# Two mixture-of-experts stages of a six-stage kernel: rows sorted by expert through memory, tiles unrolled, two tiles in flight

## The chip, the core and the metric

The kernel runs on one core of a Trainium2 chip. The core has TensorE (PE, matrix products; PEld is its loading of weights), VectorE (DVE), ScalarE (ACT), GpSimd (POOL), SyncE (SP, which here only starts transfers) and 16 DMA engines that move data between HBM and the on-chip memories SBUF and PSUM. The engines run side by side and wait for each other by semaphores. The metric is the device time of one execution in microseconds (us); three runs of the kernel before took 2529.08, 2535.51 and 2540.13 us, median 2535.51.

## The reference

Six blocks follow each other, each `x = x + block(layernorm(x))` on 8 x 64 = 512 rows of 512 numbers: A cross-attention, B a time-mixing block, C a mixture of experts, D a two-way cross-attention, E a state-space scan, F a second mixture of experts. The change is in C, F and D.

```
# C: 8 experts, two rounds; the second round reads the first one's output
gate_weights = softmax(x @ gate_W + gate_b);  topk_vals, topk_idx = top_k(gate_weights, 2)
boost = x
for i in range(2):
    eo = relu(boost @ W1[topk_idx[i]] + b1) @ W2[topk_idx[i]] + b2   # 512 -> 1024 -> 512
    outs.append(eo);  boost = boost + 0.5 * eo
return layer_norm(x + sum(topk_vals[i] * outs[i]), gamma, beta)

# F: 8 experts, both choices at once
h = x @ up_proj[e];  out_e = (silu(h[:512]) * h[512:]) @ down_proj[e]
out = sum over the row's two best experts of score * out_e
```

D projects x by three matrices (a fourth makes values) and attends with 1601 context rows of each of 8 batches in both directions: scores, softmax, weighted sum of context rows, then a gate.

## The kernel before

The six stages are written one after the other for each engine. Within a stage every engine has its own program, and the order of the work is the order in which the lines are written; there is no scheduler.

**Routed stages C and F.** A router gives each row its expert. Ranks within an expert (`ranks`, L649) place every row in a tile of 128 rows that belongs to one expert; 512 rows and 8 experts fill at most 11 tiles (`TILES_C`), and in F, where each row has two places, 15 (`TILES_F`). All tiles are run. C runs its 11 tiles twice. For each tile j (`tiles`, L678, and `step`, L733) TensorE does

- `products` (L698): 32 fp32 products 128x128 of the expert's up weights (2 MB) with the tile's rows, which stand transposed in `c_xg`;
- `gather(j + 1)` (L685): 32 fp16 products with a 0/1 matrix that VectorE makes (`gather_matrix`, L1868): they pick the next tile's rows out of all 512, split into an upper and a lower fp16 half;
- `scatter(j - 1)` (L708): 8 fp16 products with another 0/1 matrix that add the tile before to the sums of all 512 rows, which stay in four PSUM banks;
- `down_halves` (L719, stage C): 24 fp16 products 128x512, the down weights and the hidden rows each split in two halves; or `down` (L728, stage F): 4 fp32 products.

For C, ScalarE makes the upper half of the down weights (`hidden`, L1243: two instructions of 128x2048) and VectorE the lower half (L1945, two instructions), then the same for the hidden rows. `step` ends with a drain that frees the tile's weight slot. The weights of a tile are two transfers on SP's queue (`tile_weights`, L2213): a register load of the tile's expert, the up part as soon as the products of two tiles ago are done, the down part once the whole slot is free. Eight of the 11 and twelve of the 15 tiles run in hardware loops of two tiles.

**Between the rounds of C** VectorE takes the four sums out of PSUM, makes the second round's input, splits it into halves and makes the next 0/1 matrix.

**Stage D.** TensorE first makes all projections (four of 16 fp32 products 128x512 each, then the values), then for each batch b `turn_probs` (transposes of the probabilities of b - 1), `scores(b)` and `weigh_ctx(b - 1)`. Per batch SP loads 3.3 MB of transposed context (`load_keys`, into two buffers) and 3.3 MB of context rows (`load_rows`, into one buffer that stands where the first projection weights stood: its first load waits until all four projections are done).

Names: `ringS` is four PSUM banks that ScalarE empties, `ringV` four that VectorE empties; a product that fills a bank waits until its last content is emptied. `wbuf` holds two weight slots. Lines such as L412 and L1015 are helpers that several stages share.

Of the kernel before, what the change touches and what calls it, by code (L numbers as in the profile page):

```python
# [7 lines left out]
F32 = mybir.dt.float32  # L8
# [106 lines left out]
def perceiver_kernel(nc, t, stages="ABCDEF"):  # L115

    with ExitStack() as ctx:
# [109 lines left out]

        def half(n, c=None):

            v = ar.take(n // 2).bitcast(F16)  # L230
            return v if c is None else v.rearrange("p (c n) -> p c n", c=c)

        c_acc, c_res = ar.take(NT * D, NT), ar.take(NT * D, NT)
        c_hid = ar.take(8 * P, 8)
        c_h1, c_h2, c_e, c_rows = (ar.take(4 * P, 4) for _ in range(4))
        c_xg = ar.take(C * P, C)
        c_hi, c_lo = half(NT * D, NT), half(NT * D, NT)
        c_ohi, c_olo = half(D), half(D)
        c_sel = half(NT * P, NT)
        c_selT = half(N)  # L240
        c_const = ar.take(3 * P + 17)
        c_iota, c_before, c_all = (c_const[:, P * j:P * (j + 1)] for j in range(3))
        c_j, c_p = c_const[:, 3 * P:3 * P + 16], c_const[:, 3 * P + 16:3 * P + 17]
        c_rk = ar.take((NT + 1) * EXPERTS, NT + 1)
        c_diag = ar.take(NT * P, NT)
        c_bc = ar.take(2 * N, 2)
# [3 lines left out]
        c_wcol = ar.take(2)  # L250
# [3 lines left out]
        c_ohT = ar.take(N)  # L254
        c_b2 = ar.take(D)
        c_w2 = hi_lo(ar.take(8 * D), 8)
        c_hid16 = hi_lo(ar.take(8 * P), 8)
        c_sum, c_w, c_nmx = stat(4), stat(8), stat(4)
        c_tl, c_tend, c_tst, c_place = stat(8), stat(8), stat(8), stat(1)
        c_slot = stat(8).rearrange("p (k t) -> p k t", k=2)  # L260

# [13 lines left out]
        d_sel = ar.take(C * P, C)  # L275
# [3 lines left out]
        d_bqk = ar.take(N)[0:1]  # L279
        d_ones = ar.take(P)[0:1]  # L280
        d_upper = ar.take(D)[0:S]
        d_ctx = wbuf[:, 0, 0:2 * HALF_TILES * D].rearrange("p (h t n) -> p h t n", h=2, t=HALF_TILES)
# [76 lines left out]
        diag_made, split_made = sem("diag_made"), sem("split_made")  # L359
        gather_made, out_split, scattered = sem("gather_made"), sem("out_split"), sem("scattered")  # L360
        shifted = sem("shifted")
        relu_made = sem("relu_made")
        w2_hi, w2_split, hid_hi, hid_split = sem("w2_hi"), sem("w2_split"), sem("hid_hi"), sem("hid_split")
        tiles_known, wcol_made, hid_made = sem("tiles_known"), sem("wcol_made"), sem("hid_made")
# [3 lines left out]
        rows_in, rows_used = [sem("rows%d_in" % g) for g in range(4)], sem("rows_used")  # L368
        x_made, out_done = sem("x_made"), sem("out_done")
# [7 lines left out]
        def held(eng):  # L377
# [7 lines left out]
        SLOTS = ([("A", 0, 4), ("B", 1, 4), ("B", 2, 4), ("B", 3, 4)] + [("C", 4 + e, 2) for e in range(2 * TILES_C)]  # L385
                 + [("D", 26, 4), ("D", 27, 4), ("E", 28, 2)] + [("F", 29 + e, 2) for e in range(TILES_F)])
# [16 lines left out]
        def _(pe):  # L403
# [258 lines left out]
            diags = [0]  # L662

            def places_everywhere(ring):

                diags[0] += 1
                pe.wait_ge(diag_made, diags[0])
                bank = ring.claim(pe)
                for i in range(NT):
                    mm = nc.tensor.matmul(ps[:, bank, P * i:P * (i + 1)], c_all, c_diag[:, i, :], start=True, stop=True)  # L670
                ring.fill(mm)

            tiles_done = [0]

            def tiles(n_tiles, first_slot, up, down_chunks, w2_at, start_sums, gate=False, ahead=None):

                g0 = fillsS.n  # L680
                t0 = tiles_done[0]
                banks = [(fillsV.n + i) % 4 for i in range(NT)]
                pe.wait_ge(ringV.emptied, fillsV.n)
                start_sums(banks)

                def gather(j):
                    pe.wait_ge(gather_made, j + (t0 + 1))
                    bank = ringS.claim(pe)
                    for c in range(C):
                        for i in range(NT):  # L690
                            for m, rows_of in enumerate((c_hi, c_lo)):
                                mm = nc.tensor.matmul(ps[:, bank, P * c:P * (c + 1)], rows_of[:, i, P * c:P * (c + 1)],  # L692
                                                      c_sel[:, i, :], start=(i == 0 and m == 0),
                                                      stop=(i == NT - 1 and m == 1))
                    ringS.fill(mm)

                def products(j, k):

                    for half_of in range(2):
                        bank = ringS.claim(pe)  # L700
                        for f in range(4):
                            o = 4 * half_of + f
                            for c in range(C):
                                mm = nc.tensor.matmul(ps[:, bank, P * f:P * (f + 1)], up(k)[:, c, P * o:P * (o + 1)],  # L704
                                                      c_xg[:, c, :], start=(c == 0), stop=(c == C - 1))
                        ringS.fill(mm)

                def scatter(j, last=False):  # L708
                    pe.wait_ge(out_split, j + (t0 + 1))
                    for i in range(NT):  # L710
                        for m, part in enumerate((c_ohi, c_olo)):
                            mm = nc.tensor.matmul(ps[:, banks[i], :], c_selT[:, P * i:P * (i + 1)], part, start=False,  # L712
                                                  stop=(last and m == 1))
                        if last:
                            ringV.fill(mm)
                    if not last:
                        mm.then_inc(scattered, 1)

                def down_halves(j):  # L719

                    pe.wait_ge(w2_split, j * 2 + 2 * (t0 + 1))
                    pe.wait_ge(hid_split, j * 2 + 2 * (t0 + 1))
                    group(ringS, lambda b: ps[:, b, :],
                          [(c_hid16[m][:, f, :], c_w2[n][:, f, :]) for f in range(down_chunks)
                           for m, n in ((0, 0), (0, 1), (1, 0))])

                def down(j, k):
                    bank = ringS.claim(pe)  # L728
                    w2 = wbuf[:, k % 2, w2_at:w2_at + D * down_chunks].rearrange("p (c n) -> p c n", c=down_chunks)
                    for f in range(down_chunks):  # L730
                        mm = nc.tensor.matmul(ps[:, bank, :], c_hid[:, f, :], w2[:, f, :], start=(f == 0),  # L731
                                              stop=(f == down_chunks - 1))
                    ringS.fill(mm)  # L733

                def step(j, k, slot_count, first=False, last=False):
                    pe.wait_ge(slot_in[k % 2], slot_count)
                    if first:
                        pe.wait_ge(ringS.emptied, g0 + 1)
                    else:
                        pe.wait_ge(ringS.emptied, j * 4 + (g0 + (2 if ahead and last else 0)))  # L740
                    products(j, k)
                    if not last:
                        gather(j + 1)
                    if not first:
# [1690 lines left out]
```

## Time and profile before

| what | from the page and the answers |
|---|---|
| profiled execution | 2536.32 us, of which the span from first to last instruction 2534.5 us |
| median of three runs | 2535.51 us |
| mean granted TensorE clock | 0.925 of full speed |
| busy | PE 2217.5 us (87%), DVE 1344.2 (53%), ACT 899.8 (36%), POOL 603.7 (24%) |
| stage C, router's transposes to last sum | about 1174 to 1625 us |
| stage D | about 1628 to 1913 us |
| stage F | about 2256 us to the end |
| HBM | 265.75 MB read, 105 GB/s over the span |

Instructions are named as engine, line, operation, output<-input, shape and count. An fp32 product of TensorE appears as two instructions. Idle time before an instruction is put down to what ended it. A busy PE is not PE at its peak, and idle time on an engine that nobody waits for costs nothing.

### The profile page before, as it was taken

The numbers are of one execution on the slowest core, as the hardware profiler recorded it, in microseconds if no ns is written. First come the engines' busy times: TensorE is split into PE (matmuls) and PEld (weight loads), VectorE is DVE, ScalarE is ACT, GpSimd is POOL, SyncE is SP. The second block draws the span as 40 slices with busy tenths as digits, with TensorE's granted clock in tenths as the row PEclk, the third lists the DMA queues.
The fourth block names the chain that finished last, engine by engine and source line by source line (L and its number), as shares of the span: only waits on it lengthen the run. The fifth ranks groups of instructions, "written<-read, shape, count | busy, mean of one in ns | idle before, by whom it ended". The sixth has DMA issues, their size and how long they took to land.

```text
span 2534.5 us, 32912 instructions
## 1 busy us (share of the span) xinstructions
PE 2217.5 (87%) x12908; PEld 1291.4 (51%) x12908; DVE 1344.2 (53%) x2735; ACT 899.8 (36%) x1529; POOL 603.7 (24%) x236
## 2 busy tenths in 40 slices
PE   7989989898898967797999799799898687778998
PEld 3555555554555543344677577443343233246776
DVE  4545465454545569533354444404315879964554
ACT  3544453454535334110455355211113443411222
POOL 3353362534436200000000000000001179930000
PEclk9999999999999989897899899899998579988999
DMA  5022020201201040101664567617930000005553
GB/s 200 1 79 66 14 79 1 79 19 61 79 1 56 1 166 0 67 0 41 265 256 179 214 244 264 235 55 268 355 118 7 0 1 0 1 12 203 220 215 116
DMA packets 65081, 268.48 MB, mean 106 GB/s; under 512 B 5264, under 2 KB 36240, under 8 KB 51520
## 3 DMA queue, kind: packets, MB, share of 16 engines
q1 hardware_dynamic: 64960, 266.81, 28.9%
q8 instruction: 82, 1.34, 0.2%
q14 instruction: 39, 0.32, 0.0%
HBM read 265.75 MB, written 1.05 MB: 105 GB/s over the span
## 4 chain that ended last, share of the span: by engine, by line
PE 64%; DVE 10%; issue 7%; ACT 6%; POOL 6%; DMA 5%; SPq 1%; POOLq 0%; ACTq 0%; DVEq 0%
PE ps L412 33%; PE ps L704 11%; ACT arena L1085 3%; PE ps L692 3%; PE ps L712 2%; PE ps L502 2%; PE ps L731 2%; PE ps L490 2%; DMA arena<-in_ctxT 2%; DMA wbuf<-in_ctxT 2%; POOL arena L1439 2%; POOL arena L1450 2%; POOL arena L1398 2%; DVE arena L1566 1%; PE ps L884 1%
## 5 line engine op out<-in xcount | busy, mean ns | idle before, releaser
L412 PE MATMUL ps<-arena,wbuf 128*128 128x400 f16 (+2 forms) x1920 | 452.6, 389 | 18.0 <-issue 13.5
L412 PE MATMUL ps<-wbuf,arena 128*128 128x512 f16 (+2 forms) x1408 | 349.9, 405 | 5.2 <-DVE arena L1566 4.5
L412 PEld LDWEIGHTS ps<-arena,wbuf 128*128 128x128 f16 (+1 forms) x1920 | 218.0, 117 | 232.2 <-issue 129.1
L704 PE MATMUL ps<-arena,wbuf 128*128 128x128 f32 x2368 | 277.6, 279 | 20.6 <-issue 20.6
L704 PEld LDWEIGHTS ps<-arena,wbuf 128*128 128x128 f32 x2368 | 270.9, 194 | 41.9 <-issue 41.9
L1398 POOL TENSOR_TENSOR arena<-arena,cols 128x1601 f32<-128x1601 f32 x64 | 181.5, 2858 | 359.4 <-DVE small L1603 358.8
L1566 DVE SCALAR_TENSOR_TENSOR arena<-ps,arena 128x512 f16<-128x512 f32 (+2 forms) x236 | 140.2, 632 | 225.2 <-ACT arena L1038 225.2
L412 PEld LDWEIGHTS ps<-wbuf,arena 128*128 128x128 f16 (+2 forms) x1408 | 150.0, 110 | 191.6 <-issue 49.5
L1566 DVE SCALAR_TENSOR_TENSOR wbuf<-ps,wbuf 128x400 f16<-128x400 f32 (+3 forms) x256 | 138.8, 577 | 175.3 <-ACT wbuf L1038 174.1
L1038 ACT ACTIVATE wbuf<-ps 128x400 f16<-128x400 f32 (+3 forms) x256 | 122.4, 510 | 200.6 <-PE ps L412 196.0
L1015 ACT ACTIVATE arena<-ps 128x512 f32<-128x512 f32 (+1 forms) x116 | 75.0, 647 | 307.7 <-PE ps L412 106.5
L1038 ACT ACTIVATE arena<-ps 128x512 f16<-128x512 f32 (+2 forms) x236 | 117.9, 550 | 182.9 <-PE ps L412 182.7
L979 PE MATMUL ps<-arena,cols 128*128 128x512 f32 x256 | 132.7, 668 | 43.8 <-POOL arena L1450 35.2
L502 PE MATMUL ps<-cols,arena 128*128 128x128 f32 (+1 forms) x832 | 124.5, 308 | 48.8 <-ACT arena L1085 48.2
L1439 POOL TENSOR_TENSOR arena<-arena,wbuf 128x1024 f32<-128x1024 f32 x64 | 148.8, 2354 | 66.2 <-DVE arena L2159 63.2
L1467 POOL COPY arena<-arena 128x256 f32<-128x256 f32 x16 | 10.2, 671 | 640.5 <-DMA arena<-in_ctxT 548.9
L412 PE MATMUL ps<-arena 128*128 128x512 f16 (+3 forms) x592 | 148.8, 407 | 6.2 <-issue 5.6
L502 PEld LDWEIGHTS ps<-cols,arena 128*128 128x128 f32 (+1 forms) x832 | 109.7, 161 | 69.6 <-ACT arena L1085 57.8
L1596 DVE CUSTOM_DVE_ANT_0 arena<-ps,arena 128x400 f32<-128x400 f32 (+1 forms) x256 | 134.0, 569 | 11.5 <-PE ps L490 11.5
L1349 ACT ACTIVATE ps<-arena,small 128x512 f32<-128x512 f32 x128 | 83.1, 682 | 136.1 <-DVE arena L2185 117.6
L979 PEld LDWEIGHTS ps<-arena,cols 128*128 128x128 f32 x256 | 52.4, 212 | 123.1 <-issue 71.6
L1085 ACT ACTIVATE arena<-arena,small 128x1601 f32<-128x1601 f32 x64 | 103.9, 1624 | 30.3 <-DVE small L1603 30.3
(287 smaller groups left out, 3182.0 us busy)
## 6 DMA issues: line engine op xcount, KB each, us to landing
wbuf<-in_wC SPq DMA_DIRECT2D x22, 2052.0 KB, 7.3
wbuf<-in_wC SPq DMA_DIRECT2D x22, 2048.0 KB, 7.2
wbuf<-in_wF SPq DMA_DIRECT2D x15, 2048.0 KB, 7.7
wbuf<-in_ctx SPq DMA_DIRECT2D x48, 512.0 KB, 9.7
arena<-in_ctxT SPq DMA_DIRECT2D x24, 800.0 KB, 12.0
wbuf<-in_wF SPq DMA_DIRECT2D x15, 1024.0 KB, 5.0
wbuf<-in_wB SPq DMA_DIRECT2D x12, 1024.0 KB, 8.8
wbuf<-in_ctxT SPq DMA_DIRECT2D x14, 800.0 KB, 7.7
```

Of the source, the lines that this page charges most:

```text
L412: mm = nc.tensor.matmul(out(bank), a, b, start=(k == 0), stop=(k == len(pairs) - 1))
L502: mm = nc.tensor.transpose(ps[0:n, bank, P * j:P * (j + 1)], a_S[:, p % 2, P * kt:P * kt + n], ident)
L692: mm = nc.tensor.matmul(ps[:, bank, P * c:P * (c + 1)], rows_of[:, i, P * c:P * (c + 1)], c_sel[:, i, :], start=(i == 0 and m == 0), stop= ...
L704: mm = nc.tensor.matmul(ps[:, bank, P * f:P * (f + 1)], up(k)[:, c, P * o:P * (o + 1)], c_xg[:, c, :], start=(c == 0), stop=(c == C - 1))
L979: mm = nc.tensor.matmul(ps[:, Y_BANK, :], ident, e_hC[:, 2 * (j % 4) + n, :], start=(m == 0 and n == 0), stop=(m == STEPS - 1 and n == 1))
L1038: nc.scalar.activation(out, part(bank), ACT.Copy, scale=scale).then_inc(hi_made, 1)
L1085: nc.scalar.activation(a_S[:, p % 2, :], a_S[:, p % 2, :], ACT.Exp, bias=a_nm[:, p:p + 1], accum_out=a_rs[:, p:p + 1]).then_inc(probs_made, 1)
L1349: ins = nc.scalar.activation(ps[:, 2 * (j % 2) + n, :], e_de[:, c, :], ACT.Exp, scale=e_negA[:, a:a + 1])
L1398: nc.gpsimd.tensor_tensor(a_bias[:, p % 2, :], a_dist, col("slopes")[:, p:p + 1].broadcast_to([P, S2]), ALU.mult).then_inc(bias_made[p % 2 ...
L1439: nc.gpsimd.tensor_tensor(e_h[:, 2 * (j % 4):2 * (j % 4) + 2, :], dx, e_rows_of("B", j).rearrange("p (n k) -> p n k", n=2), ALU.mult).then ...
L1566: V.scalar_tensor_tensor(out=lo, in0=part(bank), scalar=scale, in1=hi, op0=ALU.mult, op1=ALU.subtract).then_inc(ring.emptied, 1)
L1596: ringV.empty(V.tensor_tensor_reduce(a_S[:, r, lo:hi], ps[:, bank, 0:hi - lo], a_bias[:, r, lo:hi], 1.0, -3e38, ALU.add, ALU.max, a_mx[:, ...
```

## The change

- **Rows are sorted through memory.** Two DRAM buffers `moe_in` and `moe_out` of 15 x 128 rows are added. VectorE turns the places into integer indices (`c_index`). GpSimd sends each 128 rows of the input to their places by one indirect transfer (`send`: 4 in each round of C, 8 in F). SP brings a sorted tile back with a plain transfer (`tile_load`, three buffers), TensorE turns it with 4 transposes (`rows_turned`). ScalarE writes each finished tile to `moe_out` by a transfer on its own queue; when all are out, GpSimd fetches 128 rows at a time (`fetch`: 4 per round of C, 8 in F) and VectorE adds them with their weights. The 0/1 matrices, `gather`, `scatter`, the fp16 split of the rows and `places_everywhere` go. The biases of C's second layer are added by separate products (`bias_rows`).
- **Two tiles in flight.** TensorE does the products of tile q + 1 and the transposes of q + 2 before the down product of q. Hidden halves are double-buffered. Loops are unrolled.
- **Weight loads.** Up and down parts have semaphores of their own and are freed separately. C's down load of tile q + 2 waits until the halves of tile q are split; F's waits until the down product of q is done. Each tile's loads stand on SP's queue as down (q + 2), up (q + 3), rows (q + 3). In stage A SP fills `moe_in` once with context rows, so that unused places hold numbers.
- **Stage D** starts `scores(0)` after two of its projections; the other two and the values stand between the batches, and keys and rows are loaded earlier.

```
+            def tiles(q0, n_tiles, down, early):            # TensorE; rows_turned: wait, 4 transposes
+                rows_turned(q0)
+                products(q0)
+                early()
+                rows_turned(q0 + 1)
+                end = q0 + n_tiles
+                for q in range(q0, end):
+                    if q + 1 < end:
+                        products(q + 1)
+                    if q + 2 < end:
+                        rows_turned(q + 2)
+                    down(q)
...
-                def gather(j):
...
-                            for m, rows_of in enumerate((c_hi, c_lo)):
-                                mm = nc.tensor.matmul(ps[:, bank, P * c:P * (c + 1)], rows_of[:, i, P * c:P * (c + 1)],
-                                                      c_sel[:, i, :], start=(i == 0 and m == 0),
...
+                def rows_out(q):                                # ScalarE
+                    if q >= 2:
+                        act.wait_ge(tile_out[q % 2], 16 * (q // 2))
+                    from_bank(c_rows[:, q % 2, :], whole, ACT.Copy, scale=scale)
+                    act.wait_ge(ringS.emptied, takes.off + takes.n)
+                    j = place_of(q)
+                    act.dma_start(moe_out[P * j:P * (j + 1), :], c_rows[:, q % 2, :]).then_inc(tile_out[q % 2], 16)
...
+                for q in range(q0, end):
+                    if q + 1 < end:
+                        hidden(q + 1)
+                    if q + 2 < end:
+                        rows_turned()
+                    rows_out(q)
+                    after(q)                                    # C: w2_upper(q + 1)
...
+            def send(src, i, n):                                # GpSimd
+                nc.gpsimd.indirect_dma_start(out=moe_in, out_offset=bass.IndirectOffsetOnAxis(ap=c_index[:, n:n + 1], axis=0),
+                                             in_=src[:, i, :], in_offset=None).then_inc(rows_sent, 16)
+            def fetch(n, n_tiles):
+                nc.gpsimd.indirect_dma_start(out=c_back[:, n, :], out_offset=None, in_=moe_out[0:P * n_tiles, :],
+                                             in_offset=bass.IndirectOffsetOnAxis(ap=c_index[:, n:n + 1], axis=0)) \
+                    .then_inc(rows_back[n], 16)
...
+                all_out(TILES_C - 1)                            # GpSimd, stage C, between the rounds
+                for i in range(NT):
+                    fetch(i, TILES_C)
+                pool.wait_ge(slots_made, 2)
+                for i in range(NT):
+                    pool.wait_ge(acc_made, i + 1)
+                    send(c_acc, i, NT + i)
...
+                def down(q):                                    # SP, stage F
+                    if q - 2 >= q0:
+                        sp.wait_ge(ringS.filled, fill_at["down", q - 2])
+                    down_load(q, t["wF"], 0, 6144)
...
+                for q in range(q0, q0 + TILES_F):
+                    if q + 2 < q0 + TILES_F:
+                        down(q + 2)
+                    if q + 3 < q0 + TILES_F:
+                        up(q + 3)
+                        tile_load(q + 3)
...
                 scores(0)                                       # TensorE, stage D
-                for b in range(1, B):
+                square(ringS, wk_c, hT)
+                pe.drain().then_inc(proj_used, 1)
+                turned_at = turn_probs(0)
+                scores(1)
+                all_emptied(ringS)
+                square(ringS, wq_s, d_kcT)
+                pe.drain().then_inc(slot_free, 1)
...
+                for b in range(2, B):
                     turned_at = turn_probs(b - 1)
                     scores(b)
+                    scores_back(b)
                     weigh_ctx(b - 1, turned_at)
+                    if b <= NT:
+                        to_rows(ringV, hT, wv_c, b - 1)
```

TensorE's order in stage C, one tile before (L704 products, L692 gather, L712 scatter, L412 down; L781 and L658 belong to the router of the second round):

```order
L781 MATMUL ps<-cols,arena 8x128 x4
L658 MATMUL ps<-arena 128x8 x14
L704 MATMUL ps<-arena,wbuf 128x128 x32
L692 MATMUL ps<-arena 128x128 x32
L712 MATMUL ps<-arena 128x512 x8
L412 MATMUL ps<-arena 128x512 x24
```

and the beginning of a round now (L730 `bias_rows`, L678 `rows_turned`, L693 products, L422 down):

```order
L730 MATMUL ps<-arena 128x512 x4
L678 MATMUL ps<-cols,arena 128x128 x4
L693 MATMUL ps<-arena,wbuf 128x128 x32
L678 MATMUL ps<-cols,arena 128x128 x4
L422 MATMUL ps<-arena 128x512 x24
```

Gather and scatter are gone, 4 transposes stand in their place, and the down product of a tile stands behind the products of the next.

SP's order in stage F for one tile before (L2224 loads the expert's number, L2217 starts a transfer of weights):

```order
L2224 ISA [waits scalar_bank_filled]
L2224 TENSOR_LOAD arena
L2224 ISA x2
L2217 ISA
L2217 DMA wbuf<-in_wF 128x4096
L2227 REGISTER_ALU
L2217 ISA [waits slot_free]
L2217 DMA wbuf<-in_wF 128x2048
```

and now (L2206, L2207 the down part of tile q + 2, L2199, L2200 the up part of q + 3, L2214 the sorted rows of q + 3):

```order
L2206 TENSOR_LOAD arena [waits scalar_bank_filled]
L2206 ISA x2
L2207 ISA
L2207 DMA wbuf<-in_wF 128x2048
L2199 TENSOR_LOAD arena [waits scalar_bank_filled]
L2199 ISA x2
L2200 ISA
L2200 DMA wbuf<-in_wF 128x4096
L2214 DMA arena<-moe_in 128x512 [waits scalar_bank_filled]
```

The up part moved behind the wait of the down part, and the tile's rows stand behind both.

GpSimd's order in stage C before (L1479 adds a vector to `x`):

```order
L1398 TENSOR_TENSOR arena<-arena,cols 128x1601 [waits row_max] x7
L1479 TENSOR_TENSOR x<-x,rows 128x512 [waits ln_rows]
L1479 TENSOR_TENSOR x<-x,rows 128x512 x3
L1467 COPY arena<-arena 128x4x64 [waits keys01_in,keys00_in]
L1467 COPY arena<-arena 128x4x64
```

and now (L1455 `send`, L1460 `fetch`, L1477 the former L1479):

```order
L1455 DMA moe_in<-hn,arena 1920x512 [waits slots_made,ln_rows,moe_in_set]
L1455 DMA moe_in<-hn,arena 1920x512 x3
L1477 TENSOR_TENSOR x<-x,rows 128x512 x4
L1460 DMA arena<-moe_out,arena 128x512 [waits odd_tile_out,even_tile_out]
L1460 DMA arena<-moe_out,arena 128x512 x3
L1455 DMA moe_in<-arena 1920x512 [waits acc_made,slots_made]
L1455 DMA moe_in<-arena 1920x512 [waits acc_made] x3
L1460 DMA arena<-moe_out,arena 128x512 [waits odd_tile_out,even_tile_out]
L1460 DMA arena<-moe_out,arena 128x512 x3
```

Sixteen indirect transfers were added to GpSimd's stage C; F has a like row of 8 and 8.

## Rows read from the trace of the kernel before

**Rows 1.** The page: chain that ended last, shares of the span.

```profile
PE 64%; DVE 10%; issue 7%; ACT 6%; POOL 6%; DMA 5%; SPq 1%; POOLq 0%; ACTq 0%; DVEq 0%
```

**Rows 2.** Windows: from:to, length, busy PE PEld DVE ACT POOL, PEclk, DMA share, GB/s.

```profile
1233.18:1266.75 33.57, 32.25 (x257) 24.09 (x257) 16.15 (x24) 17.58 (x32) 0.00 (x0) 1.00 0.66 251
2318.21:2497.07 178.86, 172.23 (x1345) 134.80 (x1345) 97.10 (x215) 41.92 (x72) 0.00 (x0) 1.00 0.58 214
1650.00:1689.00 39.00, 38.22 (x90) 16.59 (x88) 0.00 (x0) 6.93 (x11) 0.00 (x0) 1.00 0.00 0
1712.00:1740.00 28.00, 24.74 (x125) 11.02 (x124) 9.96 (x32) 3.37 (x9) 2.59 (x4) 0.94 0.47 163
1770.90:1843.30 72.40, 62.53 (x313) 24.30 (x312) 26.41 (x82) 8.17 (x21) 5.07 (x8) 1.00 1.02 352
```

**Rows 3.** Timeline of one tile in C: start, length, engine, instruction, [idle <-releaser].

```profile
1233.18 7.41 PE L704 MATMUL ps<-arena,wbuf 128*128 128x128 f32 x64 [0.56 <-issue]
1240.42 1.95 PE L692 MATMUL ps<-arena 128*128 128x128 f16 x32
1242.21 1.89 PE L712 MATMUL ps<-arena 128*128 128x512 f16 x8
1243.94 5.37 PE L412 MATMUL ps<-arena 128*128 128x512 f16 x24
1249.34 0.60 ACT L1219 ACTIVATE arena<-ps 128x512 f16<-128x512 f32 x1 [6.33 <-PE ps L412]
1250.31 3.71 ACT L1245 ACTIVATE arena<-wbuf 128x2048 f16<-128x2048 f32 x2
1252.37 4.49 DVE L1945 SCALAR_TENSOR_TENSOR arena<-wbuf,arena 128x2048 f16<-128x2048 f32 x2
```

**Rows 4.** One turn of seven transposes in D, from the timeline.

```profile
1770.07 0.98 PE L871 MATMUL ps<-cols,arena 128*128 128x128 f32 x7
```

**Rows 5.** SP: expert load; then C's transfers, all, and the first four alone.

```profile
L2224 SPq TENSOR_LOAD <-arena x37: 262/271/469, 1196.1 to 2489.8; - x37
L2217 SPq DMA_DIRECT2D wbuf<-in_wC x44: 332/337/1048, 1197.1 to 1577.9; - x44
DMA to landing us min/median/max: 7.1/14.8/21.1
```

**Rows 6.** Window in which C's first weights load; columns as in rows 2.

```profile
1205.00:1209.00 4.00, 4.00 (x6) 1.51 (x5) 0.00 (x0) 0.00 (x0) 0.00 (x0) 0.50 0.99 418
```

**Rows 7.** The page: transfers of F's weights, KB each, us to landing.

```profile
wbuf<-in_wF SPq DMA_DIRECT2D x15, 2048.0 KB, 7.7
wbuf<-in_wF SPq DMA_DIRECT2D x15, 1024.0 KB, 5.0
```

**Rows 8.** GpSimd passes: ns min/median/max, first and last start, form.

```profile
L1479 POOL TENSOR_TENSOR x<-x,rows x4: 1264/1266/1275, 1175.5 to 1179.2; 128x512 f32<-128x512 f32 x4
L1398 POOL TENSOR_TENSOR arena<-arena,cols x64: 2854/2857/2866, 45.2 to 887.6; 128x1601 f32<-128x1601 f32 x64
```

**Rows 9.** Timeline of C: places known, first products of each round, end.

```profile
1196.19 0.19 DVE L1852 TENSOR_REDUCE small<-arena 128x4 f32<-128x32 f32 x1
1215.29 9.11 PE L704 MATMUL ps<-arena,wbuf 128*128 128x128 f32 x64 [0.73 <-issue]
1426.28 9.41 PE L704 MATMUL ps<-arena,wbuf 128*128 128x128 f32 x64 [0.73 <-issue]
1615.53 2.47 DVE L1515 BATCH_NORM_STATS2 small<-arena 128x6 f32<-128x512 f32 x4
```

**Rows 10.** Timeline, the down product of a tile in F.

```profile
2343.65 3.60 PE L731 MATMUL ps<-wbuf,arena 128*128 128x512 f32 x8
```

**Rows 11.** Timeline of F: places known, first products, x written.

```profile
2277.47 0.18 DVE L1852 TENSOR_REDUCE small<-arena 128x4 f32<-128x32 f32 x1
2304.82 7.38 PE L704 MATMUL ps<-arena,wbuf 128*128 128x128 f32 x64 [0.73 <-issue]
2527.58 2.48 DVE L2023 COPY x<-ps 128x512 f32<-128x512 f32 x4 [0.70 <-PE ps L712]
```

More of the change, by code:

```diff
@@ L274, in perceiver_kernel @@
         d_PT = ar.take(HALF_TILES * P, HALF_TILES)
-        d_sel = ar.take(C * P, C)
+        d_sel = [ar.take(C * P, C) for _ in range(2)]
         d_P2 = ar.take(S)
@@ L703, in products @@
                             for c in range(C):
-                                mm = nc.tensor.matmul(ps[:, bank, P * f:P * (f + 1)], up(k)[:, c, P * o:P * (o + 1)],
+                                mm = nc.tensor.matmul(ps[:, bank, P * f:P * (f + 1)], up[:, c, P * o:P * (o + 1)],
                                                       c_xg[:, c, :], start=(c == 0), stop=(c == C - 1))
                         ringS.fill(mm)
[L708 to L744, printed above, removed]
-                        scatter(j - 1)
-                    if gate:
-                        pe.wait_ge(hid_made, j + 1)
-                        down(j, k)
-                    else:
-                        down_halves(j)
-                    pe.drain().then_inc(slot_free, 1)
@@ L753, in tiles @@
-                gather(0)
-                step(0, first_slot, filled_at[first_slot], first=True)
-                loops = (n_tiles - 3) // 2
-                with pe.Fori(0, loops, 1) as it:
-                    with fillsS.loop(it, 0, loops, 8):
-                        for m in range(2):
-                            k = first_slot + 1 + m
-                            step(it * 2 + (1 + m), k, it * 32 + filled_at[k])
-                for j in (n_tiles - 2, n_tiles - 1):
-                    if ahead and j == n_tiles - 2:
-                        ahead[0]()
-                    step(j, first_slot + j, filled_at[first_slot + j], last=(j == n_tiles - 1))
@@ L765, in tiles @@
[L765 to L769 removed]
+                    fill_at["up", q] = fillsS.n
+                rows_turned(q0)
[9 more added lines that the diff above has]
+                    down(q)
+                    fill_at["down", q] = fillsS.n
@@ L2020, in stage_f, with hidden @@
-                tiles(TILES_F, (0, 1), hidden, marks["tiles"][-1], weigh)
-                for i in range(NT):
-                    bank = ringV.take(dve)
-                    ringV.empty(V.tensor_copy(x[:, i, :], ps[:, bank, :]))
-                own()
+                ranked_rows()
+                places(TILES_F, (0, 1), 0)
+                def hidden(q):
+                    j = place_of(q)
+                    dve.wait_ge(ringS.emptied, fill_at["up", q] - 1)
+                    link(V.tensor_tensor(flat(c_e), flat(c_e), flat(c_h1), ALU.mult))
+                    dve.wait_ge(ringS.emptied, fill_at["up", q])
+                    V.tensor_tensor(c_hid[:, 4 * (j % 2):4 * (j % 2) + 4, :], c_e, c_h2, ALU.mult).then_inc(hid_made, 1)
@@ new lines, in stage_f @@
+                for q in range(2 * TILES_C, 2 * TILES_C + TILES_F):
+                    hidden(q)
+                back = 32 if "C" in stages else 16
+                for i in range(NT):
+                    for k in range(2):
+                        dve.wait_ge(rows_back[NT * k + i], back)
+                        link(V.scalar_tensor_tensor(out=x[:, i, :], in0=c_back[:, NT * k + i, :],
+                                                    scalar=c_w[:, 4 * k + i:4 * k + i + 1], in1=x[:, i, :],
+                                                    op0=ALU.mult, op1=ALU.add))
```

614 lines of the change are left out of this document (319 added, 295 removed).

## The prediction

> **What bounds the kernel now.** I read the chain of waits first: 64% of the span is TensorE, DMA has 5% and GpSimd 6% [rows 1]. Then the windows, one per changed stage. Two tiles of C take 33.57 us, of which PE is busy 32.25, at the full clock and with the DMA engines at 0.66; twelve tiles of F take 178.86 us, 14.9 each, PE busy 172.23 [rows 2]. So both are bound by TensorE and the weights are hidden. D has three different stretches: 39 us with DMA at 0 GB/s, though the context could be loading; 28 us with PE busy 24.74; and 72.4 us in which DMA is full (share 1.02, 352 GB/s) and PE is busy only 62.53. Last the timeline of one tile in C: products 7.41, gather 1.95, scatter 1.89, down 5.37, one behind the other [rows 3].
>
> **The change, C's tiles.** Gather and scatter go. Four transposes come: seven took 0.98 [rows 4], so 0.56. TensorE has 7.4 + 0.6 + 5.4 = 13.4 a tile instead of 16.8. Three other chains could be late; E is the end of a tile's down product.
>
> - The halves of the down weights have one buffer, so they are made behind E: ScalarE takes the rows out (0.60), issues their transfer (0.34, as SP's issue [rows 5]) and starts the upper half; VectorE's lower half ended 6.5 us after that start (1250.31 to 1256.86 [rows 3]). That is E + 7.5, then down 5.4: 12.9, just under TensorE's 13.4.
> - SP's down load of q + 2 waits for the halves of q, at E(q - 1) + 7.5. With a register load of 0.27 and an issue of 0.34 the batch down, up (2.1 MB each), rows and a tile going out (0.26 each), 4.72 MB, starts at E + 8.1. At 418 GB/s, which C's first loads had with the engines full [rows 6], it takes 11.3; 2.3 us of a landing do not depend on size (7.7 for 2 MB, 5.0 for 1 MB [rows 7]). The sorted rows of q + 3 stand last in it and land at E + 21.7. TensorE turns them in step q + 1, ahead of that step's down product: + 0.6 + 5.4 = 27.7 for two tiles. Pitch 13.9.
>
> I take 14.0 for C. The rows must not pass the weights for this: the first four transfers of C, issued together, landed after 7.1, 14.8 (median) and 21.1 us [rows 5], one after the other.
>
> **C's start, middle and end.** An indirect transfer is not in the trace. Its issue on GpSimd lies between 0.34 (SP's plain issue) and 2.86 (GpSimd's longest pass); I take 1.27, its pass over the same 128x512 tile [rows 8]. Landing 2.9: 2.3 + 0.6 for 256 KB. At the start the 4 sends lie beside the first weights (8.4 MB); these landed at 1199.2 + 21.1 = 1220.3, and sends and first rows (1.3 MB) push the turn to 1223.4. With cold transposes 1.1, a copy 0.6, cold products 9.1, biases 1.8 (half of F's down product [rows 10]) and the rest, E(0) = 1225.1 + 9.1 + 1.8 + 0.6 + 7.4 + 0.6 + 5.4 = 1250.0. The products start 10 us later than the 1215.29 of before [rows 9]. E(9) = 1250 + 9 x 14 = 1376; the last tile 13.1, its rows out 3.9, four fetches 5.1 + 2.9, one sum 0.7, a send 4.2, its tile back 3.2, turned 1.7: products of round two at 1410.8 (before 1426.28). Then E = 1433.9, nine pitches 1559.9, last tile 1572.9, out 3.9, fetches 8.0, sum and statistics 1.3: 1586.1 against 1618.0 (1615.53 + 2.47). **C: -31.9.**
>
> **F.** Here the wait moved. Down (q + 2), up (q + 3) and rows (q + 3) stand on SP behind E(q): issued from E + 0.6, 1 + 2.1 + 0.26 and 0.26 out = 3.67 MB, 8.8 us, + 2.3: the rows land at E + 11.7. TensorE, whose products (q + 2) ended at E + 7.4, waits for them; transposes 0.6 and down 3.6 [rows 10]: pitch 15.9, where TensorE alone has 11.6. Before: 14.9. So the removed gather and scatter are paid back with 1.0 a tile. Start: places known at 2278.3, weights, sends and rows together 8.7 MB: 2301.6, up to 2303.9 if rows land after the sends, turn 1.7, products 2305.6 (before 2304.82 [rows 11]); clock cold, so 9.1 + 0.6 + 7.4 + 0.6 + 3.6: E = 2326.9. Twelve pitches: 2517.7, two tiles of TensorE alone 14.6, out 3.9, eight fetches 10.2 + 2.9, sum 0.7: 2550.0 against 2530.06 (2527.58 + 2.48). **F: +19.9.**
>
> **D.** The amount of products is the same. Removable is PE's idle time while it waits for context: 72.4 - 62.53 = 9.9 and 28.0 - 24.74 = 3.3 [rows 2], if the loads use the 39 us at 0 GB/s. I take **-12**; bounds -16 and +5 (a projection that stands in a batch holds up the softmax behind it). The fill of `moe_in` in A lies beside a stage that waits for other things, 0, at worst its 3.9 MB at 352 GB/s, 11 us.
>
> The first rule to weigh is on transfers issued by GpSimd. The trace has none; the nearest rows are plain ones, with 2.3 us that do not depend on size and an issue of 0.34 on SP. The Trainium skill, "DMA: Bandwidth & Descriptors", Anatomy of one DMA — SWDGE (gpsimd) path, gives about 2.0 us plus bytes/436e3 for such a transfer, 2.6 for 256 KB, with no more than that for its generation; with 17 transfers on the path generated in 0.6 instead of 1.27 my sum would be 11 us lower, about 2500, an estimate; the trace of before can't show it.
>
> **Sum.** -31.9 + 19.9 - 12 = -24.0; 2536.3 (the profiled execution, 0.8 over the median shown) becomes 2512.3, as a median **2511**. Of the 17 issues on the path (5 in C's middle, 4 at its end, 8 at F's), 0.34 each would give 2495, 2.86 each 2538. D's ends give 2507 and 2528.
>
> **Rivals.**
>
> - *The indirect transfers are dear* (the other side). If each holds GpSimd 4 us, the 17 on the path cost 46 more: 2557. It decides from 2.7 us (24/17 over 1.27: no gain), and is slower by 0.5% from 3.5. For it: a scatter of rows is 128 addresses, and GpSimd needed 2.86 for one plain pass. Against it: it moves no data itself. 10%.
> - *The memory gives less.* If batches run at the 352 GB/s of D [rows 2] and not at 418, C's batch takes 13.4, pitch 15.0; F's 10.4, pitch 17.5; 18 x 1.0 + 12 x 1.6 + 6 at the starts = 43: 2554. For it: batches mix transfers of rows of 2 KB with weights, and reads with writes. Against: the weights are the same transfers as in rows 6. 12%. The Trainium skill, "DMA: Bandwidth & Descriptors", its first table, states about 358 GB/s as the limit of HBM per core, which would make this rival the rule; the 418 of this trace is above it.
> - *The sorted rows pass the weights.* Then both stages are bound by TensorE: C 13.4, F 11.6, so 18 x 0.6 + 12 x 4.3 = 62 less: 2449. Against it: the four loads that landed in order. 8%.
> - *The change of D does nothing*: its idle time is only moved, since the context of 8 batches still takes its time at 352 GB/s. 2523; 12%.
>
> **How the numbers follow.** My forecast has 58%, with its own range from 2488 to 2532 (bounds of issue time and D); the rivals as above. A measurement of this kernel can't tell less than about 0.5% (12.7 us) from no change, so faster is under 2522.8 and slower over 2548.2. Faster: three quarters of the forecast, the passing rows, half of D's rival and a tenth of the others, 0.60. Slower: most of the two dear rivals, 0.16. Same: 0.24. The range leaves out the passing rows below and the far half of the dear rivals above: 2470 to 2548.
>
> **What would show it.** Right: a pitch of C near 14 and of F near 15.9, in both PE waiting ahead of the four transposes for rows from `moe_in`; C shorter by some 32, F longer by 20; round two's products some 16 us earlier; D's 39 empty us filled. Wrong: F's pitch near 11.6 (rows pass), GpSimd's indirect issues over 2.7 us, DMA at 352 GB/s in the tile loops, C's pitch set by the halves of the down weights with DMA idle, or more idle time of PE in D than 13 us.

## The result, and the profile after

The changed kernel took 2559.87 us, median of four runs (2557.74 to 2561.6), against 2535.49: a ratio of 1.0099, with a 95% interval of 1.0084 to 1.0114. It is 1% slower. Forecast were 2511 us, a gain of 1%, and a range from 2470 to 2548.

The profiled execution has a span of 2555.9 us (before 2534.5). In both traces VectorE's statistics ahead of a layer norm mark the borders of the stages (the start of the last one; for D and E, of the group of four):

| stretch | before | after | difference | forecast |
|---|---|---|---|---|
| A and B, to 1171.86 / 1170.54 | 1171.9 | 1170.5 | -1.3 | 0 |
| C, to 1624.54 / 1612.57 | 452.7 | 442.0 | -10.7 | -31.9 |
| D, to 1912.07 / 1884.14 | 287.5 | 271.6 | -16.0 | -12 |
| E, to 2253.66 / 2224.01 | 341.6 | 339.9 | -1.7 | 0 |
| F, to the end of the span | 280.8 | 331.9 | +51.1 | +19.9 |

So the signs of all three stages came as forecast; F is 31 us worse than its term, C 21 worse, D 4 better.

The page of the kernel after: the shares of the chain, which stand against [rows 1]; the group of transposes of sorted rows (busy and mean ns of one, then idle time of TensorE just before them); then, from the list of all transfers, the one that brings these rows (count, KB, median us from issue to landing).

```profile
PE 52%; DMA 13%; DVE 10%; issue 8%; ACT 7%; POOL 7%; SPq 2%; ACTq 0%; POOLq 0%; DVEq 0%
...
L678 PE MATMUL ps<-cols,arena 128*128 128x128 f32 x148 | 30.0, 337 | 146.1 <-DMA arena<-moe_in 130.4
...
arena<-moe_in SPq DMA_DIRECT2D x37, 256.0 KB, 9.7
```

TensorE has 12 points less of the chain and DMA 8 more. Of 146.1 us in which TensorE stood idle ahead of the transposes, the rows from `moe_in` ended 130.4. A transfer of 256 KB takes 9.7 us to land where it stands behind weights; the fastest of the 37 took 2.7.

The windows of the tile loops (columns as in [rows 2]): nine tiles of C in each round, twelve of F, then in F one wait for the rows, what follows it, and a stretch that begins inside the wait.

```profile
1252.36:1384.27 131.91, 119.72 (x825) 90.22 (x823) 52.10 (x36) 74.07 (x125) 0.00 (x0) 0.97 0.78 304
1446.00:1573.10 127.10, 116.41 (x824) 89.41 (x823) 52.10 (x36) 74.08 (x125) 0.00 (x0) 1.00 0.78 303
2299.90:2520.10 220.20, 160.74 (x915) 121.86 (x914) 16.61 (x24) 34.52 (x60) 0.00 (x0) 0.84 0.52 201
2307.05:2311.68 4.63, 0.01 (x1) 0.01 (x1) 0.69 (x1) 0.60 (x1) 0.00 (x0) 0.81 0.81 340
2311.68:2318.20 6.52, 6.52 (x14) 3.29 (x15) 0.00 (x0) 0.60 (x1) 0.00 (x0) 0.61 0.01 3
2310.00:2316.00 6.00, 4.33 (x9) 2.27 (x10) 0.00 (x0) 0.60 (x1) 0.00 (x0) 0.50 0.14 52
```

F has 18.35 us a tile (220.2 / 12) where before had 14.9 [rows 2], and the granted clock is 0.84 over the loop. PE's busy time went down by only 11.5 us against the same twelve tiles before, although gather and scatter are gone. The last three rows show why: in a wait of 4.63 us the clock falls, and the 6.5 us behind it run at 0.61 of full speed, with DMA at 0.01, so no transfer disturbs them. From 2310 to 2316 us the clock is 0.50, the lower of its two levels. C has 14.66 and 14.12 us a tile.

One tile of F, from the timeline (SPq are SP's issues: down, up, rows):

```profile
2299.74 7.31 PE L693 MATMUL ps<-arena,wbuf 128*128 128x128 f32 x64
...
2300.66 0.35 SPq L2207 DMA_DIRECT2D wbuf<-in_wF  x1
2301.79 0.34 SPq L2200 DMA_DIRECT2D wbuf<-in_wF  x1
2302.18 0.77 SPq L2214 DMA_DIRECT2D arena<-moe_in  x1
2311.68 1.12 PE L678 MATMUL ps<-cols,arena 128*128 128x128 f32 x4 [4.63 <-DMA arena<-moe_in]
...
2312.58 5.65 PE L422 MATMUL ps<-wbuf,arena 128*128 128x512 f32 x8
```

The rows land at 2311.7, 11.8 us after the end of the last down product at 2299.9. The four transposes then take 1.12 (a warm turn is 0.60) and the down product 5.65, against 3.60 in [rows 10].

### The profile page after: what moved, and what is told of

Same layout as the page of the kernel before. It is cut to its first block, busy times and chain, and to the rows that moved or that the text cites. A ratio compares the mean times of both kernels' runs of the same rounds, so it can differ in the third digit from the quotient of the medians.

```text
span 2555.9 us, 29040 instructions
## 1 busy us (share of the span) xinstructions
PE 2110.1 (83%) x11520; PEld 1219.1 (48%) x11520; DVE 1193.5 (47%) x2306; ACT 879.0 (34%) x1489; POOL 637.8 (25%) x268
## 4 chain that ended last, share of the span: by engine, by line
PE 52%; DMA 13%; DVE 10%; issue 8%; ACT 7%; POOL 7%; SPq 2%; ACTq 0%; POOLq 0%; DVEq 0%
PE ps L422 35%; DMA arena<-moe_in 9%; ACT arena L1049 3%; PE ps L693 3%; PE ps L831 2%; POOL arena L1417 2%; POOL arena L1428 2%; DVE arena L1899 2%; PE ps L512 2%; DMA wbuf<-in_ctxT 2%; PE ps L500 2%; PE ps L794 2%; POOL arena L1376 2%; DVE arena L1588 1%; PE ps L528 1%
## 5 line engine op out<-in xcount | busy, mean ns | idle before, releaser
L422 PE MATMUL ps<-arena,wbuf 128*128 128x400 f16 (+2 forms) x1920 | 450.7, 388 | 17.2 <-issue 15.0
L422 PE MATMUL ps<-wbuf,arena 128*128 128x512 f16 (+2 forms) x1528 | 425.3, 436 | 5.2 <-DVE arena L1588 4.5
L422 PEld LDWEIGHTS ps<-arena,wbuf 128*128 128x128 f16 (+1 forms) x1920 | 217.5, 117 | 229.7 <-issue 126.2
L422 PEld LDWEIGHTS ps<-wbuf,arena 128*128 128x128 f16 (+2 forms) x1528 | 181.2, 123 | 227.0 <-issue 85.1
L693 PEld LDWEIGHTS ps<-arena,wbuf 128*128 128x128 f32 x2368 | 278.5, 197 | 16.3 <-issue 13.8
L693 PE MATMUL ps<-arena,wbuf 128*128 128x128 f32 x2368 | 279.5, 281 | 5.8 <-issue 5.8
L979 ACT ACTIVATE arena<-ps 128x512 f32<-128x512 f32 x150 | 95.3, 637 | 517.9 <-PE ps L422 276.6
L1460 POOL DMA_INDIRECT arena<-moe_out,arena x16 | 19.0, 1187 | 658.9 <-DMA moe_out<-arena 654.9
L1899 DVE SCALAR_TENSOR_TENSOR arena<-wbuf,arena 128x2048 f16<-128x2048 f32 x44 | 98.9, 2289 | 158.8 <-ACT arena L1204 158.8
L422 PE MATMUL ps<-arena 128*128 128x512 f16 (+3 forms) x592 | 156.6, 423 | 17.4 <-DVE arena L1899 16.4
L678 PE MATMUL ps<-cols,arena 128*128 128x128 f32 x148 | 30.0, 337 | 146.1 <-DMA arena<-moe_in 130.4
L1618 DVE CUSTOM_DVE_ANT_0 arena<-ps,arena 128x400 f32<-128x400 f32 (+1 forms) x256 | 134.0, 568 | 11.5 <-PE ps L500 11.5
## 6 DMA issues: line engine op xcount, KB each, us to landing
wbuf<-in_wC SPq DMA_DIRECT2D x22, 2048.0 KB, 11.7
```

The lines of the kernel that those rows point to most:

```text
L422: mm = nc.tensor.matmul(out(bank), a, b, start=(k == 0), stop=(k == len(pairs) - 1))
L693: mm = nc.tensor.matmul(ps[:, bank, P * f:P * (f + 1)], up[:, c, P * o:P * (o + 1)], c_xg[:, c, :], start=(c == 0), stop=(c == C - 1))
L979: ringS.empty(nc.scalar.activation(out, part(bank), func, **kw))
L1618: ringV.empty(V.tensor_tensor_reduce(a_S[:, r, lo:hi], ps[:, bank, 0:hi - lo], a_bias[:, r, lo:hi], 1.0, -3e38, ALU.add, ALU.max, a_mx[:, ...
L1899: V.scalar_tensor_tensor(out=flat(c_w2[1])[:, cut], in0=w[:, cut], scalar=W_UP, in1=flat(c_w2[0])[:, cut], op0=ALU.mult, op1=ALU.subtract) ...
```

## The experiments

Eight kernels, in three groups: the order on SP's queue and the clock (e1 to e3, e5), stage D (e4, e7), the starts of the stages (e6, e8).

**e1: in F a tile's rows go ahead of its weights and of the wait in front of them.**

```
                 for q in range(q0, q0 + TILES_F):
+                    if q + 3 < q0 + TILES_F:
+                        tile_load(q + 3)
                     if q + 2 < q0 + TILES_F:
                         down(q + 2)
                     if q + 3 < q0 + TILES_F:
                         up(q + 3)
-                        tile_load(q + 3)
```

> One edit: in F each tile's sorted rows (q + 3) are started on SP ahead of the down load (q + 2), which waits for the end of a down product E. Theory (the rows stand last in a queue whose head waits for E, they land 11.9 us after it, TensorE waits 4.6 us and its granted clock falls, so that the transposes take 1.12 instead of 0.56 and the down product 5.2 to 6.1 instead of 3.6): no wait ahead of the transposes, pitch from 18.4 to TensorE's own 11.6 to 12.2, twelve times 6.2 to 6.8 us less, 2478 to 2486 us. Rival (memory can't bring 3.4 MB faster, the wait moves to the up weights of q + 3): pitch 14 to 16, 2507 to 2531. Rival (the clock of this stage is low for another reason): no wait, but products at the lower level, pitch 14 or more.

Measured: 2478.2 us, ratio to before 0.9774 (0.9749 to 0.9799); 82 us less than after. The timeline of one tile, and the window of the same twelve tiles:

```profile
2294.39 7.31 PE L693 MATMUL ps<-arena,wbuf 128*128 128x128 f32 x64
2301.54 0.60 PE L678 MATMUL ps<-cols,arena 128*128 128x128 f32 x4
2301.97 3.60 PE L422 MATMUL ps<-wbuf,arena 128*128 128x512 f32 x8
2307.06 7.41 PE L693 MATMUL ps<-arena,wbuf 128*128 128x128 f32 x64 [1.49 <-DMA wbuf<-in_wF]
```

```profile
2294.39:2434.10 139.71, 134.15 (x914) 108.74 (x913) 16.62 (x24) 33.24 (x60) 0.00 (x0) 1.00 0.82 314
```

No wait stands ahead of the transposes; the down product takes 3.60; the clock is 1.00. The pitch is 11.64 us, and DMA moves 314 GB/s where it had 201. The rival that memory could not bring the weights faster falls: what is left of it is a wait of up to 1.5 us for the up weights in six tiles. The bytes are the same as in after.

What the moved line changed is seen in SP's issues of the same stretch (down, up, rows), and in the landing of the loop's rows, first in e1, then in after:

```profile
2295.30 0.35 SPq L2207 DMA_DIRECT2D wbuf<-in_wF  x1
2296.43 0.35 SPq L2200 DMA_DIRECT2D wbuf<-in_wF  x1
2296.83 0.75 SPq L2214 DMA_DIRECT2D arena<-moe_in  x1
...
DMA to landing us min/median/max: 9.4/9.6/11.0
...
DMA to landing us min/median/max: 9.4/9.7/11.1
```

The rows still follow down and up on the queue, and they land as long after their issue as before. But they are the rows of one tile later: issued at 2296.83, they are turned at 2314.31, 17.5 us behind, where after had 9.5 (2302.18 to 2311.68). Their issue no longer stands behind SP's wait for the end of a down product. So e1 shows what it is worth to ask one tile earlier; it does not show rows that land sooner because they pass weights.

**e2: more work for TensorE, in the time of the wait.**

```
+                        twice = half_of == 1 and 2 * TILES_C + 2 <= q < 2 * TILES_C + TILES_F - 1
-                        for f in range(4):
+                        for f in list(range(4)) * (2 if twice else 1):
```

> After, with more work and nothing else: in F twelve of the products compute their second half twice (32 products, 3.65 us, into the same bank), so that TensorE works while it would wait for the rows. The rows still land 11.9 us after E. Theory (the idle time lowers the granted clock): idle time about 1 us, transposes 0.6, down product 3.6, pitch 18.4 to about 16.1, so 12 x 2.3 = 27 us less: 2533. Rival (the slow down product has another cause, as the transfers that land beside it): it stays at 5.2 to 6.1, pitch 18.4, 2560. Rival (the added work is on the path): 12 x 3.65 more, 2604.

Measured: 2540.27 us, 19.6 less than after, with 44 us of work more. Window of twelve tiles, and two tiles from the timeline:

```profile
2304.57:2507.94 203.37, 181.10 (x1298) 153.73 (x1298) 16.62 (x24) 34.53 (x60) 0.00 (x0) 0.98 0.57 217
```

```profile
2304.40 10.88 PE L694 MATMUL ps<-arena,wbuf 128*128 128x128 f32 x96
2317.79 0.79 PE L678 MATMUL ps<-cols,arena 128*128 128x128 f32 x4 [2.51 <-DMA arena<-moe_in]
2318.37 5.21 PE L422 MATMUL ps<-wbuf,arena 128*128 128x512 f32 x8
...
2336.75 0.66 PE L678 MATMUL ps<-cols,arena 128*128 128x128 f32 x4 [2.46 <-DMA arena<-moe_in]
2337.24 3.60 PE L422 MATMUL ps<-wbuf,arena 128*128 128x512 f32 x8
```

The pitch is 16.95 us and the clock 0.98. Ten of the twelve down products take 3.60, two 5.2 to 5.3; the granted clock is 1.00 over the fast one shown and 0.69 over the slow one, with DMA at 0.00 over both. That settles what the clock has in it: the wait for the rows stays, and only because TensorE works through part of it do the transposes and down products behind it run at full speed. The forecast of 27 us was not reached, since in some tiles the rows landed later (13.2 us after the down product here; 12.6 on average, for 12.1 in after) and two tiles still were slow. Idle times of 2.46 and 2.63 us were followed by a fast down product, 2.51 by a slow one, so no bound on the idle time is read from this.

**e3: the same edit in C.**

```
                 for q in range(2 * TILES_C):
+                    if q % TILES_C < TILES_C - 3:
+                        tile_load(q + 3)
                     if q + 2 < 2 * TILES_C:
                         down(q + 2)
...
                         up(q + 3)
-                        if q % TILES_C < TILES_C - 3:
-                            tile_load(q + 3)
```

> One edit: in C the sorted rows (q + 3) are started on SP ahead of the down load (q + 2). Theory (C's pitch of 14.65 in the first round and 14.1 in the second is set by rows that stand last): pitch 13.4, TensorE's own, 9 x 1.25 + 9 x 0.7 = 18 us less, 2542. Rival (C is bound by the bytes of a batch, 4.7 MB a tile): the wait moves to the up weights, pitch over 14, less than 5 us gained. Rival (the halves of the down weights are next): PE waits for VectorE ahead of the down product, pitch 13.5 to 14, 5 to 15 us less.

Measured: 2530.78 us, 29 less than after (21.5 by the profiled spans). One tile, then the last tile of round one:

```profile
1278.21 7.31 PE L693 MATMUL ps<-arena,wbuf 128*128 128x128 f32 x64
1285.36 0.60 PE L678 MATMUL ps<-cols,arena 128*128 128x128 f32 x4
1285.97 5.37 PE L422 MATMUL ps<-arena 128*128 128x512 f16 x24
1291.18 7.30 PE L693 MATMUL ps<-arena,wbuf 128*128 128x128 f32 x64
...
1376.71 7.77 PE L422 MATMUL ps<-arena 128*128 128x512 f16 x24 [7.59 <-DVE arena L1899]
```

All nine pitches of a round are close to 12.96 us, with no wait for rows and at most 0.7 us for a half of the weights. C was not bound by bytes: DMA moves 348 GB/s there at a share of 0.88 (304 at 0.78 in after). The last row shows what is left: the last down product of a round stands 7.59 us for the halves of its weights and then runs at a lower clock (7.77 for 5.37).

**e5: both edits.**

> The edits of e1 and e3 together: rows first on SP in both stages. Theory (both waits are of the same kind and independent): C's pitch 12.96 as in e3, F's 11.64 as in e1; e1's 2478 less the 21 to 29 us of e3, 2449 to 2457. Rival (C's gain in e3 is partly a better state of the clock in another stage, or the stages share something): less than 15 us under e1, over 2463.

Measured: 2451.0 us, ratio 0.9675 (0.9643 to 0.9708). The two gains add: 82 and 29 separately, 109 together.

**e4 and e7: stage D in its old order**, once on after and once on e5. The edit puts back the old `stage_d` of four engines and SP's old order of keys and rows:

```
-                load_rows(0, (0, 1))
-                load_keys(2)
...
+                sp.wait_ge(slot_free, 5)
+                load_rows(0)
+                for b in range(2, B):
+                    load_keys(b)
+                    load_rows(b - 1)
```

> Stage D goes back to its old order on all engines (projections and values first, then the batches; keys and rows loaded as before); C and F as in after. Theory (D's gain is its own: 287.5 to 271.6 us between the statistics ahead of D and of E): D takes 287 again, 2576 in all. Rival (D is shorter because C ends in another way, with loads of D's weights earlier): D stays at 272 to 280, 2560 to 2568.

> e5 with stage D in its old order, on the same chip as e5: what D's part is worth in total time. Theory (D is 15 us longer, as its statistics of e4 said, and the later stages follow): e5 + 15. Rival (the total gives back half of it, as the medians of e4, 8 us over after, would have it): e5 + 8.

Measured: 2568.0 us, 8.1 more than after; and 2463.43, 12.4 more than e5 on the same chip. The windows of D, first in after, then in e4:

```profile
1612.57:1884.14 271.57, 257.22 (x1048) 116.50 (x1048) 76.62 (x209) 43.89 (x86) 10.11 (x16) 0.97 0.59 209
```

```profile
1611.97:1898.49 286.52, 262.06 (x1048) 117.14 (x1048) 75.73 (x209) 43.88 (x86) 10.10 (x16) 0.95 0.56 198
```

D alone is 15 us longer in both (286.5 for 271.6; 286.6 for 271.5). From the old order to the new one TensorE's idle time in D falls from 24.5 to 14.4 us and its busy time from 262.1 to 257.2, with the clock at 0.97 for 0.95. The totals show less than 15, and the other traces say why: with the new order D takes 271.5 to 277.8 us in the seven of them (274.1 on average), with the old one 286.5 to 287.5 in three, and each pair above holds one of the two shortest. On average D's new order is worth 13 us. Other stages move too: in e7's trace C was 4.9 us shorter than in e5's, in the same instructions.

**e6: earlier rows at the start of C and F.**

```
-                for q in range(2):
-                    sp.wait_ge(slot_free, 3 + q)
-                    up(q)
-                    down(q)
+                sp.wait_ge(slot_free, 3)
+                up(0)
                 sp.wait_ge(rows_sent, 16 * NT)
                 for q in range(3):
                     tile_load(q)
+                sp.wait_ge(slot_free, 4)
+                up(1)
+                down(0)
+                down(1)
                 up(2)
```

> e5, and in both stages SP's first transfers stand in another order: up(0), wait for the sent rows, three tiles of rows, then up(1), down(0), down(1), up(2), where it was up(0), down(0), up(1), down(1), wait, rows, up(2). Theory (the sends land 15.5 us after their issue and the rows 20 us later because 6.3 to 8.4 MB of weights share the DMA engines with them): first products of C from 1223 to about 1210, first down product's end 13 us earlier, first products of F about 9 us earlier: 22 us under e5, 2427 to 2435. Rival (the start is bound by the bytes of two tiles, whatever their order, since down(0) comes later): E(0) stays, 0 to 5 us under e5.

Measured: 2444.12 us, 7 under e5 where 22 were expected. F gave its part (239.8 us for 250.3). C did not, and the timeline shows who held it:

```profile
1208.85 1.09 PE L678 MATMUL ps<-cols,arena 128*128 128x128 f32 x4 [3.64 <-issue]
...
1221.21 3.71 ACT L1204 ACTIVATE arena<-wbuf 128x2048 f16<-128x2048 f32 x2 [37.32 <-DMA wbuf<-in_wC]
...
1224.83 0.58 ACT L979 ACTIVATE arena<-ps 128x512 f32<-128x512 f32 x1
1225.50 9.83 PE L693 MATMUL ps<-arena,wbuf 128*128 128x128 f32 x64 [15.56 <-issue]
```

The rows were turned at 1208.85, but ScalarE stands in its program at the copy of the first down weights, which now land later; only then does it empty the transposes' bank. The products began at 1225.50. The wait had moved to an engine that does its work in order.

**e8: ScalarE copies the rows first.**

```
                 rows_turned()
+                first()            # C, round one: w2_upper(0), which stood ahead of tiles()
                 hidden(q0)
```

and on SP `up(0)`, rows, `down(0)`, `up(1)`, `down(1)`, `up(2)`.

> e6 with two more edits in C. Seen in e6: C's first rows were turned at 1208.85, 12 us earlier, but the products began at 1225.50, since ScalarE stood at the copy of the first down weights, which come later now, ahead of its copy of the turned rows. Now ScalarE copies the turned rows first, and SP's order is up(0), rows, down(0), up(1), down(1), up(2). Theory (that copy alone held the start): first products at about 1211, E(0) near 1239 instead of 1257.6, so 13 to 18 us under e6's 2444: 2426 to 2431. Rival (the bytes of the first two tiles bound E(0) anyway): E(0) 1250 or later, 2437 to 2444.

Measured: 2433.08 us, 11 under e6 where 13 to 18 were expected, ratio to before 0.961 (0.9594 to 0.9626). Transposes and first products:

```profile
1207.55 1.09 PE L678 MATMUL ps<-cols,arena 128*128 128x128 f32 x4 [3.53 <-issue]
1209.43 8.80 PE L693 MATMUL ps<-arena,wbuf 128*128 128x128 f32 x64 [0.79 <-issue]
```

The first down product ends at 1237.6 instead of 1257.8, so the rival that bytes bound it is out. This is the fastest kernel of the study: 4% under before, 5% under after.

## Why the prediction was wrong

**What bounds the kernel, and the mechanism: right.** The forecast had the sorted rows as the last of a batch on SP's queue, TensorE waiting for them ahead of the transposes, the rows in F at E + 11.7 and its pitch over that of before. They landed at E + 11.7 to 12.0 in ten tiles of twelve, at 13.0 and 13.3 in two. The rival that the rows pass the weights did not happen.

**The step that failed: F's pitch of 15.9.** It was summed as 11.7 + 0.6 + 3.6, with the transposes and the down product at full clock. The granted clock in this loop is not the 1.00 of [rows 2], where TensorE had hardly a gap (busy 172.23 of 178.86): behind a wait of 4.6 to 6.2 us the products begin at the lower of its two levels (1.2 and 2.4 GHz), and the term is 0.7 to 1.1 + 4.6 to 6.2. From the landing of the rows to E it is 6.25 us on average, where 4.2 were summed. That is 2.05 us a tile, twelve times: 25 of the 31 us by which F missed. Another 5 are the rows, which landed at E + 12.1 on average instead of 11.7. e2 changes the clock and leaves the wait for the rows (F 18.6 us shorter in its trace); e1 takes away both (82). The prediction did count cold products at the starts, where [rows 6] show 0.50; it did not ask what its own new wait would do to the clock. The Trainium skill, "TensorE: Matmul & The Clock Gate", HAM oscillation — how this bites in real kernels, tells of a loop whose every turn waits for a DMA and starts cold. The traces agree: clock 0.84 over the loop of after, 0.98 in e2 and 1.00 in e1.

**C: -10.7 for -31.9, the same term for about half of it.** E(0) came 2.4 us late, the nine pitches of round one 5.9 and of round two 1.1 (14.66 and 14.12 for 14.0), the two last tiles 1.4 and 2.7, the first tile of round two 2.4, the end 4.0; 19.9 in all (the other 1.3 is C's earlier start). Rows of C after:

```profile
1332.81 0.66 PE L678 MATMUL ps<-cols,arena 128*128 128x128 f32 x4 [2.90 <-DMA arena<-moe_in]
1333.30 7.04 PE L422 MATMUL ps<-arena 128*128 128x512 f16 x24
...
1347.93 5.37 PE L422 MATMUL ps<-arena 128*128 128x512 f16 x24
...
1363.78 0.66 PE L678 MATMUL ps<-cols,arena 128*128 128x128 f32 x4 [3.33 <-DMA arena<-moe_in]
1364.27 7.04 PE L422 MATMUL ps<-arena 128*128 128x512 f16 x24
...
1391.87 6.95 PE L422 MATMUL ps<-arena 128*128 128x512 f16 x24 [7.59 <-DVE arena L1899]
1418.64 1.12 PE L678 MATMUL ps<-cols,arena 128*128 128x128 f32 x4 [19.83 <-DMA arena<-moe_in]
1420.49 9.93 PE L693 MATMUL ps<-arena,wbuf 128*128 128x128 f32 x64 [0.73 <-issue]
```

Two tiles of round one ran their down product in 7.04 for 5.37, behind waits of 2.9 and 3.3 us; the last tiles and the first products of round two are cold as well. Products at a lower clock are about 10 of the 19.9 us, an estimate: 3.3 in these two tiles, 4.1 in the two last tiles, and in the first tiles of both rounds 2.9 (products of 9.6, 9.0 and 9.9 us for 9.1, 7.4 and 9.1). Two pieces are not the clock: the biases took 3.70 at a clock of 1.00 where 1.8 were taken, and the last tile's rows were out in memory 8.0 us after its down product where 3.9 were taken (1588.8 to 1596.8). The rest is nine pitches of 14.3 and 14.1 us without that part, for 14.0, and smaller pieces. TensorE's own turn in C, summed as 13.4, is 12.96 in e3. Between the rounds 21.7 us from the last down product to the next products were forecast, and 21.7 measured.

**The terms for indirect transfers: close.** Issue 1.27, from GpSimd's pass over a tile [rows 8]; measured:

```profile
L1460 POOL DMA_INDIRECT arena<-moe_out,arena x16: 947/1014/1880, 1401.8 to 2546.8; - x16
...
DMA to landing us min/median/max: 3.3/3.8/4.3
```

About 1.0 in GpSimd, with 0.3 between two, and 3.8 to land where 2.9 was taken. So the rival of dear transfers (from 2.7 us) is out. The Trainium skill's fixed 2.0 us and bytes/436e3 ("DMA: Bandwidth & Descriptors", Anatomy of one DMA — SWDGE (gpsimd) path) give 2.6 for 256 KB, an estimate; no fetch landed under 3.3, and the four sends of C's round two landed after 2.7 to 3.0. The 0.6 us to generate a transfer, from which the prediction worked out 2500, equals the second term, which is for moving the data; measured, each of the 32 transfers held GpSimd 0.95 to 1.9 us.

**The rival of less memory: undecided by after, out by e1 and e3.** Its time, 2554, was near the result, for another reason. Where the engines had work at the start of C they moved 403 GB/s (1196.4 to 1220, share 0.99), and with the rows asked for earlier the same bytes came in time in C and at most 1.5 us late in F. In C's loop of after they moved 390 GB/s while they worked (an estimate, 304 / 0.78), between the 418 of the forecast and the 352 of the rival: for 4.72 MB 0.8 us, 0.4 a tile.

**D: right**, -16.0 for -12, and 13 on average over all traces. The stretch that moved 0 GB/s [rows 2] is filled: 109 to 214 GB/s from 1632 to 1700 us. The forecast counted only idle time; of the 15 us between e4 and after 10 are idle time and 5 are busy time, at a higher clock.

So in F the time went where the forecast said it would, with one more cost behind each wait; in C that cost was about half of the miss. The chance of 0.16 for slower came from dear transfers and memory, neither of which was the cause.

## What to carry to other kernels

A wait that a change brings to TensorE costs the wait and then the lower clock behind it: price what follows at both levels, and fill or remove the wait before counting what was saved. A transfer whose buffer is free belongs ahead of an instruction that waits: one moved line asked for the rows one tile earlier, worth 82 us in F and 29 in C, with about the same time to land. Ahead of large transfers a small one also lands sooner: the first three tiles of rows in C took 2.6 to 3.2 us in e6, with the weights behind them, and 5.6 to 6.1 in e5. After such an edit look at every engine that does its work in order, as ScalarE did in e6: its next instruction may wait for the transfer that was moved back.

## What the runs showed of the hardware

An indirect transfer of 128 rows of 2 KB holds GpSimd 0.95 to 1.9 us. Its landing depends on the company: 3.3 to 4.3 us for fetches at the end of a round. The first row below is of twelve sends, the landing behind it of all 16; then come the median of the twelve, which share the DMA engines with the first weights of C and F, and that of the four in C's round two:

```profile
L1455 POOL DMA_INDIRECT moe_in<-hn,arena x12: 960/969/1196, 1196.1 to 2259.7; - x12
...
DMA to landing us min/median/max: 2.7/11.0/15.5
...
moe_in<-hn,arena POOLq DMA_INDIRECT x12, 13.1
...
moe_in<-arena POOLq DMA_INDIRECT x4, 2.8
```

The four landed after 2.7 to 3.0 us, with the DMA engines at 0.46 (166 GB/s, 1409 to 1417 us); the twelve took 8.5 to 15.5, with the engines at 0.99 in C (403 GB/s). In e6, with only one load of weights beside them, the slowest took 8.6.
